# First attention scores: two heads in the two 64-row halves of the array, in place of one head over 128 rows

## The chip, the cores and the metric

The kernel runs on one NeuronCore of a Trainium2 chip. Its time is the device time of one launch, in microseconds (us). The kernel before was timed three times: 705.63 us median (705.37 to 709.05). TensorE (PE in the rows; PEld is its weight load) multiplies, VectorE (DVE) takes the row maxima, ScalarE (ACT) takes exponentials, GpSimd (POOL) does small vector work, and SyncE (SP) issues most DMA transfers.

## The reference, cut to what matters

A block of adaptive layer norm, causal attention with low-rank projections, a low-rank MLP, and a mixture-of-experts layer with the best 2 of 8 experts. B = 8 sequences of S = 512 tokens, D = 128, 16 heads of 8 channels. The change is in the attention alone:

```python
Q = einsum('bsd,dhr,hre->bhse', x, q_U, q_V) + q_b      # K and V in the same way
scores = einsum('bhse,bhte->bhst', Q, K) / sqrt(8)
scores = where(causal, scores, -1e9)
attn = softmax(scores, axis=-1)                          # max over t, exp, divide by the sum
ctx = einsum('bhst,bhtd->bhsd', attn, V)
```

## The kernel before, in words

**Scores twice.** Q and K are each split into three bf16 parts, and the six largest products of parts (PRODUCTS) are stacked on the contraction: 6 x 8 channels = 48 rows for a head (SROWS). The scores are computed twice. The *first scores* (`s1`, lines 1232 to 1250) have queries on the partitions and serve only for the maximum of each query: DVE's reduce_max (`take_max`, line 1669). The negated maxima, again in three bf16 parts, come back over a transpose (line 1254) and DRAM as rows 48 to 50 of the query stack. The *second scores* (`s2`, lines 1257 to 1278) have keys on the partitions, contain the maximum by those three rows, and go through ACT's exp (line 989) into the product with V (`context`, line 1293).

**Groups and halves.** Work goes by groups of four heads, 4 groups to a sequence, 32 groups in all. Of a group's heads j = 0..3, the keys of even j lie on partitions 0 to 63 and those of odd j on 64 to 127 (`k_st[..., g, j // 2, :]`). The query stack `q_st[..., g, j, :]` has a slot for each j over all 128 partitions: head j's rows in its own half, zeros in the other. A first-score product therefore contracts over 128 rows, and the zeros drop the other head. The zeros are written once by ACT (line 972), and rows 48 to 50 are cleared at each load by a block of zero rows in DRAM (`q_d[k, 6]`, lines 534 to 537). The second scores read 51 rows of one half, and issue a product of either half in turn, into two PSUM banks.

**Units.** The first scores of a group are 12 units (`S1_UNITS`), called S0 to S11 here: S0 to S3 hold two heads each for query tiles 0 and 1, S4 to S11 one head each for query tiles 2 and 3. A unit is one *mask product* over 128 rows (line 1245, the identity times an upper triangle of -1e30, 256 columns for two heads or 128 for one) and then one or two *score products* (line 1248) of 128, 256, 384 or 512 columns, all added up in one bank. Even and odd units of a pair (S0 and S1, S2 and S3, ...) hold even and odd heads.

**The ring.** The units go round three PSUM banks (`ps_r`), with a few other results between them in a fixed order (`ring_order`): the transposed maxima M between S3 and S4; per sequence the transpose T of x, the projections K or V between S5 and S6; the projection Q between S7 and S8; the output projection O between S1 and S2; a transpose U after S11. `bank()` makes PE wait until what stood in that bank three places earlier has been taken: for a unit, by DVE's reduce_max.

**A step.** PE's order is written out (`step`, lines 1306 to 1341). Step n does, in this order: s2 units 0 and 1 of group n; the first quarter of group n-1's context; S0 to S3 of group n+3; s2 units 2 and 3; the rest of the context; M; S4, S5; T, K or V where due; S6, S7; Q where due; s2 units 4 and 5; S8 to S11. DVE takes the maxima in the same order, with pieces of layer norms after S3 and S7. Every engine executes its own list in order.

## Time and profile before

| | |
|---|---|
| time, median of 3 runs | 705.63 us |
| the profiled execution | 709.65 us, span 707.9 us |
| PE busy | 628.1 us, 89% |
| DVE busy | 445.9 us, 63% |
| ACT busy | 408.7 us, 58% |
| granted clock, mean over the span | 0.973 |

The profiled execution is 0.6% longer than the median; its own span is 1.7 us shorter than its time. Attention with its 32 groups fills the span from about 42 us to 400 us; behind it come the MLP, the routing and the experts. Busy times are of one execution. A matmul's duration in the rows includes its way through the array, so matmuls that follow each other overlap in the list: the distance between two starts says how long the first kept the array.

### The profile page before, as it was taken

How to read it: one execution, taken by the hardware profiler on the slowest of the kernel's cores; microseconds unless marked ns; L12 is line 12 of the kernel's file. 1: busy time of each engine (PE TensorE's matmuls, PEld its weight loads, DVE VectorE, ACT ScalarE, POOL GpSimd, SP SyncE). 2: the span in 40 equal slices, each digit the busy share in tenths (PEclk: the TensorE clock that was granted, in tenths of full speed). 3: DMA queues.
4: the chain of work that ended last, by engine and by line, in shares of the span. 5: the costliest groups of instructions: out<-in, count | busy, mean ns of one | idle time of the engine just before them, and what ended most of it. 6: DMA issues, size and time to landing. Idle time of an engine off the chain costs nothing.

```text
span 707.9 us, 15411 instructions
## 1 busy us (share of the span) xinstructions
PE 628.1 (89%) x5358; PEld 414.5 (59%) x5389; DVE 445.9 (63%) x1346; ACT 408.7 (58%) x720; POOL 302.0 (43%) x480
## 2 busy tenths in 40 slices
PE   3876899999898989999988977999897999999997
PEld 2542444444354444444434656766666999999993
DVE  4756987878788786777751878777672222222227
ACT  4430767667676757756667475666434555555550
POOL 4331433234342524322323438666671455454452
PEclk9877999999999999999999998999999999999999
DMA  9652233334343432432283411211236687777769
GB/s 199 199 174 69 79 119 114 119 103 149 102 147 103 154 123 99 161 110 81 79 243 109 133 49 54 80 51 50 66 98 193 204 224 222 234 215 229 231 206 330
DMA packets 86125, 100.97 MB, mean 143 GB/s; under 512 B 13008, under 2 KB 68216, under 8 KB 85952
## 3 DMA queue, kind: packets, MB, share of 16 engines
q1 hardware_dynamic: 76896, 87.19, 40.4%
q0 software_dynamic: 4544, 9.45, 3.7%
q10 hardware_dynamic: 4608, 3.35, 1.8%
q8 instruction: 43, 0.70, 0.4%
q14 instruction: 34, 0.28, 0.1%
HBM read 60.28 MB, written 37.57 MB: 138 GB/s over the span
## 4 chain that ended last, share of the span: by engine, by line
PE 51%; DVE 13%; DMA 12%; SPq 7%; ACT 6%; POOL 5%; issue 5%; another core or an unknown queue 0%; POOLq 0%; ACTq 0%; DVEq 0%
PE ps_pv L1293 8%; PE ps_r L1478 7%; PE ps_s L1468 6%; PE ps_r L1248 5%; DVE row_max L1669 5%; DMA arena<-slots_d 5%; PE ps_r L1245 4%; PE ps_pv L1364 4%; POOL slots_d L910 3%; PE ps_s L1276 3%; PE ps_r L1223 2%; PE ps_s L1372 2%; PE ps_s L1272 2%; ACT arena L1081 2%; DMA k_d<-arena_early 1%
## 5 line engine op out<-in xcount | busy, mean ns | idle before, releaser
L1669 DVE TENSOR_REDUCE row_max<-ps_r 128x1 f32<-128x384 f32 (+3 forms) x384 | 206.7, 594 | 66.4 <-PE ps_r L1248 58.5
L989 ACT ACTIVATE arena<-ps_s 128x1024 f32<-128x1024 f32 (+1 forms) x192 | 159.1, 881 | 71.6 <-PE ps_s L1276 70.6
L1245 PE MATMUL ps_r<-later_q,ident_b 128*128 128x128 bf16 (+1 forms) x384 | 91.7, 245 | 23.7 <-DVE row_max L1669 17.0
L956 POOL DMA_INDIRECT y_d<-arena,target x78 | 75.0, 962 | 87.8 <-DVE arena L1878 75.6
L1248 PE MATMUL ps_r<-arena 128*128 128x128 bf16 (+3 forms) x481 | 110.4, 299 | 0.0
L1245 PEld LDWEIGHTS ps_r<-later_q,ident_b 128*128 128x128 bf16 x384 | 36.1, 98 | 83.8 <-DVE row_max L1669 43.0
L1874 DVE TENSOR_TENSOR arena<-ps_r,arena_early 128x256 f32<-128x256 f32 x39 | 16.6, 425 | 107.2 <-PE ps_r L1478 107.2
L1293 PE MATMUL ps_pv<-arena 128*32 128x512 f32 (+3 forms) x1024 | 82.2, 439 | 0.1
L910 POOL DMA_INDIRECT slots_d<-arena,slots x64 | 65.4, 1021 | 18.2 <-issue 17.9
L1276 PE MATMUL ps_s<-arena 51*128 51x256 bf16 (+3 forms) x512 | 59.6, 297 | 0.0
L1478 PEld LDWEIGHTS ps_r<-arena 128*128 128x128 f32 x480 | 58.2, 192 | 1.5
L1248 PEld LDWEIGHTS ps_r<-arena 128*128 128x128 bf16 x512 | 50.9, 99 | 13.7 <-issue 3.3
L1478 PE MATMUL ps_r<-arena 128*128 128x128 f32 x480 | 58.3, 275 | 0.0
L1144 ACT ACTIVATE arena<-ps_s,arena 128x256 f32<-128x256 f32 x120 | 50.4, 471 | 13.5 <-PE ps_s L1468 12.8
L1468 PE MATMUL ps_s<-arena 128*128 128x256 f32 x240 | 56.8, 379 | 0.0
L831 POOL TENSOR_SCALAR neg_part<-row_max 128x16 bf16<-128x16 f32 x32 | 8.4, 261 | 91.4 <-DVE row_max L1669 91.4
L1468 PEld LDWEIGHTS ps_s<-arena 128*128 128x128 f32 x240 | 43.3, 190 | 4.6
L1293 PEld LDWEIGHTS ps_pv<-arena 128*32 128x32 f32 x1024 | 26.7, 109 | 31.4 <-issue 25.2
L1272 PE MATMUL ps_s<-ident_h,lower_k 64*128 64x64 bf16 (+1 forms) x384 | 39.8, 204 | 5.2 <-ACT arena L989 4.7
L770 POOL TENSOR_TENSOR var_eps<-moments,ln_eps 128x4 f32<-128x4 f32 x24 | 4.9, 205 | 82.6 <-DVE moments L1494 82.6
L1102 ACT ACTIVATE arena<-ps_s,cols 128x512 f32<-128x512 f32 x32 | 21.5, 685 | 30.8 <-PE ps_s L1372 30.1
L1272 PE MATMUL ps_s<-ident_h,upper_k 64*128 64x64 bf16 (+1 forms) x384 | 38.6, 197 | 0.0
(236 smaller groups left out, 1122.3 us busy)
## 6 DMA issues: line engine op xcount, KB each, us to landing
arena<-in_ew SPq DMA_DIRECT2D x30, 514.0 KB
ctx_d<-ctx_raw SPq DMA_DIRECT2D x32, 256.0 KB, 3.2
arena<-q_d SPq DMA_DIRECT2D x64, 102.0 KB
arena<-k_d SPq DMA_DIRECT2D x64, 96.0 KB
arena<-slots_d SPq DMA_DIRECT2D x39, 132.0 KB, 3.1
arena_early<-in_ew SPq DMA_DIRECT2D x9, 514.0 KB
arena<-y_d SPq DMA_DIRECT2D x8, 512.0 KB, 5.9
q_d<-arena_early SPq DMA_DIRECT2D x8, 384.0 KB, 2.8
```

Source lines behind the costliest of these rows:

```text
L910: pool.indirect_dma_start(slots_d[:], bass.IndirectOffsetOnAxis(ap=slots[:, c, i:i + 1], axis=0), n3x[:, c, i, :], None).then_inc(scattere ...
L956: pool.indirect_dma_start(y_d[:], bass.IndirectOffsetOnAxis(ap=target[:, k, c:c + 1], axis=0), res[:, k, c, :], None).then_inc(put[k], 16)
L989: act.activation(dst, src, ACT.Exp, scale=SCALE).then_inc(exp_done, 1)
L1144: act.activation(x_hidden[:, k, f], ps_s2[:, 2 * (k % 2) + f // 2, (f % 2) * SLOTS:(f % 2 + 1) * SLOTS], ACT.Relu, bias=x_w[k][:, FF + NF ...
L1245: pe.matmul(diag, ident_b[:], later_q[:].unsqueeze(1).to_broadcast([P, len(js), P]), start=True, stop=False, skip_group_check=True)
L1248: mm = pe.matmul(bnk[:, k * keys:(k + 1) * keys], q_st[b % 2][:, g, j, i * P:(i + 1) * P], k_st[b % 2][:, g, j // 2, 0:keys], start=False, ...
L1272: pe.matmul(banks[half][:, :, at:at + HALF], stationary[whole], near, start=(at == 0), stop=False, skip_group_check=True)
L1276: mm = pe.matmul(banks[j % 2][:, k // 2, :], k_st[b % 2][rows, g, j // 2, kt * P:(kt + 1) * P], q_st[b % 2][rows, g, j, kt * P:S], start=F ...
L1293: mm = pe.matmul(ps_pv[32 * j:32 * j + 32, kt * P:S], v_sb[b % 2][:, kt, GROUPS * j + g, :], probs[:, p % 2, at:at + length], start=(kt == ...
L1468: mm = pe.matmul(ps_s2[:, 2 * (k % 2) + f // 2, (f % 2) * SLOTS:(f % 2 + 1) * SLOTS], x_w[k][:, f * P:(f + 1) * P], tok_t[:, k], start=Tru ...
L1478: mm = pe.matmul(ps_s1[:, k % 2, c * P:(c + 1) * P], x_hidden[:, k, f, c * P:(c + 1) * P], x_w[k][:, FF + f * D:FF + (f + 1) * D], start=( ...
L1669: dve.reduce_max(row_max[:, m % 2, js[0] % 2, j:j + len(js), i], src, AXIS.X).then_inc(max_taken, 1)
```

## The change

A pair of units is now one block of code. PE waits for both banks, does both mask products over 128 rows, and then the score products of the even and the odd head in turn, each over its own 48 rows: the even head in the array's rows 0 to 63, the odd one in rows 64 to 127, into two banks. Each unit still has its own increment of `s1_done`. The query stack loses its zeros: two slots instead of four, loaded as the key stack is, 48 rows at a time; the zero block in DRAM, ACT's two clears and their waits go. The place of everything else in the arena is unchanged. DVE's list is unchanged.

```diff
-        q_st = [first.take(GROUPS, JH, S, dt=BF16) for k in range(2)]
+        q_st = [first.take(GROUPS, 2, S, dt=BF16) for k in range(2)]
+        first.at += GROUPS * 2 * S
...
-                    sp.wait_ge(v_zeroed, 1)
-                    for k in range(2):
-                        sp.dma_start(q_d[k, len(PRODUCTS)].rearrange("p (c s) -> p c s", c=2),
-                                     zeros[:].bitcast(BF16).unsqueeze(1).to_broadcast([P, 2, S // 2])).then_inc(zero_rows, 16)
...
-                                sp.dma_start(q_st[b % 2][HALF * half:HALF * half + QROWS, g, half:JH:2], q_rows[0:QROWS, heads, :])\
+                                sp.dma_start(q_st[b % 2][HALF * half:HALF * half + SROWS, g], q_rows[0:SROWS, heads, :])\
...
-                            sp.dma_start(q_st[b % 2][row:row + MROWS, g, half:JH:2], src[:, half]).then_inc(max_loaded[m % 2], 16)
+                            sp.dma_start(q_st[b % 2][row:row + MROWS, g], src[:, half]).then_inc(max_loaded[m % 2], 16)
...
-                    for stack in q_st:
-                        act.activation(stack[:].rearrange("p g j s -> p (g j s)").bitcast(F32), zeros[:, 0:1].to_broadcast([P, GROUPS * JH * S // 2]), ACT.Copy)\
-                            .then_inc(q_zeroed, 1)
...
-                        for u in units:
+                        for u in units[::2]:
                             i, js = S1_UNITS[u]
-                            n = NS1 * m + u
+                            keys = P * (i + 1)
                             if u == 0:
                                 pe.wait_ge(st_loaded[g], 64 * (b + 1))
-                            bnk = bank("S", n)
-                            keys = P * (i + 1)
-                            diag = bnk[:, 0:len(js) * keys].rearrange("p (j s) -> p j s", j=len(js))[:, :, keys - P:keys]
-                            pe.matmul(diag, ident_b[:], later_q[:].unsqueeze(1).to_broadcast([P, len(js), P]), start=True, stop=False,
-                                      skip_group_check=True)
+                            banks = [bank("S", NS1 * m + u + half)[:, 0:len(js) * keys].rearrange("p (j s) -> p j s", s=keys) for half in range(2)]
+                            for half in range(2):
+                                pe.matmul(banks[half][:, :, keys - P:keys], ident_b[:], later_q[:].unsqueeze(1).to_broadcast([P, len(js), P]),
+                                          start=True, stop=False, skip_group_check=True)
                             for k, j in enumerate(js):
-                                mm = pe.matmul(bnk[:, k * keys:(k + 1) * keys], q_st[b % 2][:, g, j, i * P:(i + 1) * P],
-                                               k_st[b % 2][:, g, j // 2, 0:keys], start=False, stop=True, skip_group_check=True)
-                            mm.then_inc(s1_done, 1)
+                                for half in range(2):
+                                    rows = slice(HALF * half, HALF * half + SROWS)
+                                    mm = pe.matmul(banks[half][:, k, :], q_st[b % 2][rows, g, j // 2, i * P:(i + 1) * P],
+                                                   k_st[b % 2][rows, g, j // 2, 0:keys], start=False, stop=True, skip_group_check=True)
+                                    if k == len(js) - 1:
+                                        mm.then_inc(s1_done, 1)
```

PE's list at S0 to S3 of a group, before (L1245 the mask, L1248 the scores, `later_q` the triangle; in square brackets what the row waits for):

```order
L1245 MATMUL ps_r<-later_q,ident_b 128x256 [waits max_taken,st_loaded1]
L1248 MATMUL ps_r<-arena 128x128 x2
L1245 MATMUL ps_r<-later_q,ident_b 128x256 [waits max_taken]
L1248 MATMUL ps_r<-arena 128x128 x2
L1245 MATMUL ps_r<-later_q,ident_b 128x2x128 [waits max_taken]
L1248 MATMUL ps_r<-arena 128x256 x2
L1245 MATMUL ps_r<-later_q,ident_b 128x2x128 [waits max_taken]
L1248 MATMUL ps_r<-arena 128x256 x2
L1272 MATMUL ps_s<-ident_h,lower_k 128x64 [waits exp_done]
```

The same place now (L1236 the mask, L1241 the scores, L1266 the next s2 unit's first mask):

```order
L1236 MATMUL ps_r<-later_q,ident_b 128x256 [waits max_taken,st_loaded1]
L1236 MATMUL ps_r<-later_q,ident_b 128x256
L1241 MATMUL ps_r<-arena 128x128 x4
L1236 MATMUL ps_r<-later_q,ident_b 128x2x128 [waits max_taken]
L1236 MATMUL ps_r<-later_q,ident_b 128x2x128
L1241 MATMUL ps_r<-arena 128x256 x4
L1266 MATMUL ps_s<-ident_h,lower_k 128x64 [waits exp_done]
```

The masks of a pair stand together in front of its scores, and the wait of S3 (bank of S0) now stands ahead of S2's mask. The second place is S4 to S7 on PE, in a step without a projection between them, before (`ps_s` after it is the next s2 unit):

```order
L1254 MATMUL ps_r<-ident_b,neg_part 48x128 [waits max_taken,max_split]
L1245 MATMUL ps_r<-later_q,ident_b 128x128 [waits max_taken]
L1248 MATMUL ps_r<-arena 128x384
L1245 MATMUL ps_r<-later_q,ident_b 128x128 [waits max_taken]
L1248 MATMUL ps_r<-arena 128x384
L1245 MATMUL ps_r<-later_q,ident_b 128x128 [waits act_emptied]
L1248 MATMUL ps_r<-arena 128x384
L1245 MATMUL ps_r<-later_q,ident_b 128x128 [waits max_taken]
L1248 MATMUL ps_r<-arena 128x384
L1272 MATMUL ps_s<-ident_h,lower_k 128x2x64 [waits exp_done]
```

And now:

```order
L1248 MATMUL ps_r<-ident_b,neg_part 48x128 [waits max_taken,max_split]
L1236 MATMUL ps_r<-later_q,ident_b 128x128 [waits max_taken]
L1236 MATMUL ps_r<-later_q,ident_b 128x128
L1241 MATMUL ps_r<-arena 128x384 x2
L1236 MATMUL ps_r<-later_q,ident_b 128x128 [waits max_taken,act_emptied]
L1236 MATMUL ps_r<-later_q,ident_b 128x128
L1241 MATMUL ps_r<-arena 128x384 x2
L1266 MATMUL ps_s<-ident_h,lower_k 128x2x64 [waits exp_done]
```

S6, which waited only for ACT to take M out of its bank, now also waits for what S7 waits for: that DVE has taken S4.

## Rows read from the trace of the kernel before

**Rows 1.** The page: engines' busy time; one group (busy, mean ns | idle before).

```profile
PE 628.1 (89%) x5358; PEld 414.5 (59%) x5389; DVE 445.9 (63%) x1346; ACT 408.7 (58%) x720; POOL 302.0 (43%) x480
...
L1669 DVE TENSOR_REDUCE row_max<-ps_r 128x1 f32<-128x384 f32 (+3 forms) x384 | 206.7, 594 | 66.4 <-PE ps_r L1248 58.5
```

**Rows 2.** Busy time of each engine in steps of attention (stretch, length, engines, clock).

```profile
256.57:266.52 9.95, 8.91 (x108) 4.41 (x105) 7.52 (x17) 5.71 (x9) 0.99 (x5) 1.00 0.39 125
...
sum 41.18, PE 38.37 PEld 19.47 DVE 29.94 ACT 28.26 POOL 14.29; mean PE 9.59 PEld 4.87 DVE 7.48 ACT 7.06 POOL 3.57
```

**Rows 3.** The chain that ended last, 254 to 264 us, its shares by line.

```profile
by line: DVE row_max L1669 34.3%; PE ps_pv L1293 24.3%; PE ps_r L1245 10.8%; PE ps_r L1248 10.5%; PE ps_s L1276 7.7%; DVE after_n L1540 5.1%; PE ps_s L1272 4.5%; issue 3.8%; PE ps_r L1254 1.7%
```

**Rows 4.** PE in order of time, 254.5 to 258 us (start, duration, what).

```profile
254.54 0.23 PE L1245 MATMUL ps_r<-later_q,ident_b 128*128 128x128 bf16 x1 [0.69 <-DVE row_max L1669]
254.61 0.38 PE L1248 MATMUL ps_r<-arena 128*128 128x512 bf16 x1
254.92 0.20 PE L1272 MATMUL ps_s<-ident_h,lower_k 64*128 64x64 bf16 x2
...
254.99 0.38 PE L1276 MATMUL ps_s<-arena 51*128 51x512 bf16 x2
255.21 0.19 PE L1272 MATMUL ps_s<-ident_h,lower_k 64*128 64x64 bf16 x2
...
255.27 0.38 PE L1276 MATMUL ps_s<-arena 51*128 51x512 bf16 x2
255.58 1.06 PE L1293 MATMUL ps_pv<-arena 128*32 128x512 f32 x8
256.57 0.28 PE L1245 MATMUL ps_r<-later_q,ident_b 128*128 128x256 bf16 x1
256.69 0.28 PE L1248 MATMUL ps_r<-arena 128*128 128x128 bf16 x2
256.81 0.27 PE L1245 MATMUL ps_r<-later_q,ident_b 128*128 128x256 bf16 x1
...
257.49 0.28 PE L1245 MATMUL ps_r<-later_q,ident_b 128*128 128x256 bf16 x1
...
257.92 0.20 PE L1272 MATMUL ps_s<-ident_h,lower_k 64*128 64x64 bf16 x2
```

**Rows 5.** DVE in order of time, the same step.

```profile
257.01 0.43 DVE L1669 TENSOR_REDUCE row_max<-ps_r 128x2 f32<-128x256 f32 x1 [0.73 <-PE ps_r L1248]
260.51 0.56 DVE L1669 TENSOR_REDUCE row_max<-ps_r 128x1 f32<-128x384 f32 x1 [1.04 <-PE ps_r L1248]
...
261.44 1.01 DVE L1669 TENSOR_REDUCE row_max<-ps_r 128x1 f32<-128x384 f32 x2
...
262.89 0.68 DVE L1669 TENSOR_REDUCE row_max<-ps_r 128x1 f32<-128x512 f32 x1
```

**Rows 6.** PE in order of time, S4 to S7 of the same step.

```profile
260.08 0.23 PE L1245 MATMUL ps_r<-later_q,ident_b 128*128 128x128 bf16 x1
260.14 0.33 PE L1248 MATMUL ps_r<-arena 128*128 128x384 bf16 x1
260.31 0.22 PE L1245 MATMUL ps_r<-later_q,ident_b 128*128 128x128 bf16 x1
...
261.12 0.23 PE L1245 MATMUL ps_r<-later_q,ident_b 128*128 128x128 bf16 x1 [0.22 <-DVE row_max L1669]
```

**Rows 7.** PE in order of time, two projections in the two steps behind.

```profile
272.14 1.10 PE L1223 MATMUL ps_r<-arena_early,w_qkv 128*128 128x512 f32 x2 [0.20 <-ACT arena_early L996]
...
277.83 1.11 PE L1303 MATMUL ps_r<-w_out,ctx_n 128*128 128x128 f32 x8
```

**Rows 8.** SP's issues in order of time (start, duration of the issue, what).

```profile
3.75 1.29 SPq L536 DMA_DIRECT2D q_d<-zeros  x2
...
56.11 0.72 SPq L586 DMA_DIRECT2D arena<-q_d  x1
56.88 0.56 SPq L589 DMA_DIRECT2D arena<-k_d  x1
```

More of the change, by code:

```diff
@@ L308, in adaln_block @@
         after_d = dram("after_d", (B, P, S))
-        q_d = dram("q_d", (2, len(PRODUCTS) + 1, P, S), BF16)
+        q_d = dram("q_d", (2, len(PRODUCTS), P, S), BF16)
         k_d = dram("k_d", (2, len(PRODUCTS), P, S), BF16)
@@ L384, in attend @@
             pairs_done, w_qkv_ready, small_done, small_copied = sem("pairs_done"), sem("w_qkv_ready"), sem("small_done"), sem("small_copied")
-            consts, consts2, k_ones, v_ones, q_zeroed = sem("consts"), sem("consts2"), sem("k_ones"), sem("v_ones"), sem("q_zeroed")
+            consts, consts2, k_ones, v_ones = sem("consts"), sem("consts2"), sem("k_ones"), sem("v_ones")
             x_stats, x_moments, x_eps, x_rstd = sem("x_stats"), sem("x_moments"), sem("x_eps"), sem("x_rstd")
@@ L393, in attend @@
             filled = {u: sem("filled_" + u) for u in ("T", "Q", "K", "V", "M", "O", "U")}
-            act_emptied, dve_emptied, zero_rows = sem("act_emptied"), sem("dve_emptied"), sem("zero_rows")
+            act_emptied, dve_emptied = sem("act_emptied"), sem("dve_emptied")
             qk_rest_ready, qk_mid, qk_low = sem("qk_rest_ready"), sem("qk_mid"), sem("qk_low")
@@ L557, in store_stack @@
                                 wait(sp, st_loaded[g], 64 * (b - 1))
-                        dst = (q_d, k_d)[m][b % 2, 0:len(PRODUCTS)].rearrange("k p s -> p k s")
+                        dst = (q_d, k_d)[m][b % 2].rearrange("k p s -> p k s")
                         part = qk_part[:, m]
@@ L577, in load_stack @@
                             wait(sp, k_ones, b + 1)
-                            wait(sp, q_zeroed, b + 1)
-                            wait(sp, zero_rows, 32)
                         wait(sp, s2_done, NS2 * (GROUPS * (b - 2) + g + 1))
@@ L1276, in s2 @@
                             mm = pe.matmul(banks[j % 2][:, k // 2, :], k_st[b % 2][rows, g, j // 2, kt * P:(kt + 1) * P],
-                                           q_st[b % 2][rows, g, j, kt * P:S], start=False, stop=True, skip_group_check=True)
+                                           q_st[b % 2][rows, g, j // 2, kt * P:S], start=False, stop=True, skip_group_check=True)
                         mm.then_inc(s2_done, 1)
```

## The prediction
> **What bounds the kernel now.** I read the page's busy shares first: PE 89%, DVE 63% [rows 1], so the obvious reading is that PE is the bound and that fewer columns on PE mean less time. The same page speaks against it: DVE's maxima, 206.7 us, sat idle for another 58.5 us until first scores came [rows 1]. Then I took the busy times step by step. One step is 9.95 us with PE busy 8.91 and DVE 7.52, and four steps in a row, one sequence, are 41.18 us, with the clock granted in full [rows 2]. Neither engine alone fills a step. The chain of waits says why: in ten microseconds DVE's maxima are 34% of it, the rest is nearly all PE, 24% the context product [rows 3]. PE and DVE hand over to each other. The timelines show where. S0's maximum starts at 257.01, after DVE has idled 0.73, and the mask of S3 starts 0.05 after it ends (257.01 + 0.43 = 257.44, then 257.49): three banks, so S3 waits for S0 [rows 4, 5]. From S4 (260.51) to S8's end (262.89 + 0.68 = 263.57) DVE sets the pace, and in the step before, S11's mask waited 0.69 for S8 in that way [rows 4, 5]. From there PE leads again, through s2, context, S0 to S3, s2, context, to S4. What counts is thus how soon PE delivers the first unit of each stretch, and how soon the last bank comes back, not PE's sum.
>
> **What the change saves on PE.** Score columns per step: 4 products each of 128, 256, 384 and 512 columns make 5,120. Two halves do run side by side: the two 512-column s2 products at 254.99 are followed by the next unit's mask at 255.21, 0.22 later, what one such product takes alone (512 columns at 2.4 GHz are 0.213) [rows 4]. So 2,560 columns go, 1.07 us per step.
>
> **What it adds on PE.** Passing between products of 128 rows and of 64 costs about 0.10: S11's scores start at 254.61, need 0.21, and s2 starts at 254.92; back, 255.27 + 0.21 = 255.48, and the context product starts at 255.58 [rows 4]. Inside one form there is no such gap: 260.14 plus 0.16 for 384 columns, and the next mask at 260.31 [rows 6]. Before, a step passes to s2 three times and back to the masks once, 4 times between those two. After, each of the six pairs goes from masks to scores (6), and goes back to the next pair's mask three times and from s2 once (4), and s2 follows the scores without a gap: 10. Six more, 0.6 us. "Changing tiling mode (not just tile) drains the TensorE", says the Trainium skill (TensorEngine Tiling (Array Packing), Key Properties); the trace agrees, with 0.10 each. PE's own work would shrink by 1.07 - 0.6 = 0.47 us per step.
>
> **What it does to the hand-over.** Each pair has two masks and a drain ahead of its first scores, and waits for both banks before its first mask. Times from S0's mask in the plain step (256.57 = 0).
> - *S0 to S3.* Before, S0's maximum starts at 0.44, ends at 0.87, S3's mask is at 0.92, s2 at 257.92 - 256.57 = 1.35 [rows 4, 5]. After: the two masks of 256 columns end at 0.23 (0.12 for the first after a pause, 0.11 for the next), the drain 0.33, and S0's second score product starts 0.06 later at 0.39. Its maximum starts 0.26 behind that (before: 256.69 + 0.06 = 256.75, and 257.01), at 0.65, and ends at 1.08. S2 and S3 together wait for it: masks from 1.13, drain over at 1.46, two pairs of 256 columns until 1.67, s2 at 1.68. That is +0.33 per step, though PE has less to do.
> - *S4 to S8.* Before, 260.51 - 260.08 = 0.43 from S4's mask to its maximum [rows 5, 6]. After, one more mask (0.05) and the drain (0.10): 0.58. S6 could start its mask at once; now it waits with S7 for S4's maximum: 0.58 + 0.56 + 0.05 = 1.19, and its own maximum starts 0.58 later, at 1.77, where it was 261.44 - 260.08 = 1.36. S8's followed it by 262.89 - 261.44 = 1.45 (two maxima, two pieces of a norm) [rows 5]; that order stays. +0.41.
> - *S10 and S11.* They wait for S8 as S11 did. Mask to s2 was 254.92 - 254.54 = 0.38, after 0.11 + 0.10 + 0.21 = 0.42, +0.04 [rows 4].
>
> Plain step: 0.33 + 0.41 + 0.04 = 0.78 us longer. DVE's shift at S3 is larger (S3's maximum about 0.77 later), but 1.04 of idle before S4 covers it [rows 5].
>
> *Other steps.* With V between S5 and S6, the ring makes S6 wait for S4 and S7 for S5, so the pair waits for S5; DVE gets S6 about 0.7 later and the step is +0.79 by the same sum. With T and Q, PE's path through ACT to Q (it idles 0.20 before Q [rows 7]) is the longer one: +0.33 from the front, 0.08 less PE time for S4 and S5, two more drains around Q, the last +0.04: +0.52 as I work it out. With O between S1 and S3, its 1.1 us [rows 7] covers the wait for S0, so S0 to S3 comes 0.14 earlier, DVE's S2 0.28 later, and behind it S6 0.2 to 0.5 later: +0.45. The 28 steps from the fifth group on: 9 plain x 0.78 = 7.0, 7 with V x 0.79 = 5.5, 5 with T and Q x 0.52 = 2.6, 7 with O x 0.45 = 3.2. Sum 18.3. The groups ahead of them have no context product yet, but the same pairs; those on the chain, about two, give +0.8.
>
> **Cover and given back.** Twice a sequence's reciprocal on DVE waits for a DMA of sums, and later steps give that DMA more time: up to -1.0. GpSimd's split of a group's maxima begins when its S11 is taken, and M is transposed only behind the next group's S3 and most of a context product; ACT idles between exps (58% busy [rows 1]); SP's loads come steps ahead: I put nothing there. If that cover were gone, M would be late and PE would stop ahead of S4 by as much.
>
> **Removed edits.** ACT's two clears lie at the start, where ACT waits for PE afterwards anyway: 0. The two stores of zeros take SP 1.29 us to issue [rows 8] and share the DMA engines with the first weights, which PE waits for: between 0 and -1.3; I take -0.7, half. A q load is issued in 0.72, a k load in 0.56, and the new q load has the k load's form [rows 8]; the first sequence's 8 loads, 4 of them q in a row on the chain: 4 x 0.16 = -0.6, of which about half stays, since a DMA landing follows: -0.3. Together -1.0.
>
> **Sum.** 18.3 + 0.8 - 1.0 - 1.0 = +17.1 us. Against the profiled execution's own 709.65 that is 726.8; on the median of 705.63 it gives 722.7. The profiled execution is 0.6% above the median, so I put the forecast on the median: 722.5.
>
> **Rivals.**
> - *PE is the bound (faster).* If the masks and scores are only PE time and DVE keeps up, a step loses 0.47: 29 steps x 0.47 = 13.6, with the start's -1.0 about 691. For it: PE 89% busy, and halves side by side as shown. Against: the wait of S3 for S0 is there already with three banks, and joining it to S2's cannot shorten it. The Trainium skill gives up to 2x for a contraction of 64 or less (TensorEngine Tiling (Array Packing), Theoretical Speedup), and warns on the same page that PSUM's emptying may become the bottleneck (PSUM Bottleneck); rows 4 show the first for s2 alone, rows 1 the second.
> - *Only half of the waits arrive on the chain.* The place is S4 to S8: where norm pieces on DVE overlap the wait for S6, the 0.41 falls to the 0.15 of the first delivery. Then 0.52 in 21 steps and about 0.35 in the others: 10.9 + 2.5 = 13.4, 719. If S0's wait too is hidden by half (0.17) and so is S4's late delivery (0.08), it is 0.25 per step: 28 x 0.25 = 7, less 1 at the start: 712.
> - *No change.* Needs a drain that costs nothing between masks and scores (weights loaded ahead), which leaves PE 1.07 shorter against the joined waits. Then plain steps are +0.78 - 0.1 for each of the three stretches, and the steps with projections about -0.1: not zero, unless the start gives 1.3 and DVE catches up elsewhere. I get 705 to 709 only with all of them.
> - *The halves don't run side by side* in these banks. Then a pair's scores cost up to 0.21 more: 0.2 at S0 to S3, 0.16 and 0.2 behind: about +0.4 per step, 29 x 0.4 = 12 more, 734. Against: s2 has the same halves and runs side by side [rows 4].
>
> **Chances.** Forecast's own case, 717 to 729: 0.58. Half of the waits, 709.2 to 717: 0.19. Serial halves or a worse knock-on, above 729: 0.08. PE-bound, faster: 0.08. No change: 0.07. A measurement of this kernel tells about 0.5% (3.5 us) from no change. Faster 0.08, same 0.07, slower 0.85. The range leaves out the PE-bound case and the no-change case, and the upper end: 709 to 732.
>
> **What would show it.** In the profile after: (1) the two score products of a pair start together, as s2's do; if they start a full product apart, the serial rival holds. (2) About 0.1 between the end of a pair's second mask and its first score, and 0.1 back; none before s2. (3) S2's mask 1.1 us after S0's instead of 0.46, with the releaser DVE. (4) DVE's idle before maxima grows from 66.4 to over 80 us while PE's busy time falls. (5) Four steps of a sequence take 43.8 instead of 41.2 us. (6) The first group's scores start 0 to 1.3 us earlier. I am wrong if (5) shows less than 42.0, above all if (3) shows S2's mask early, or if DVE starts S0 as early as before.

## The result, and the profile after

The changed kernel takes 763.65 us (median of 10 runs, 757.42 to 767.83); the kernel before, beside it, 707.28 (10 runs, 705.37 to 709.27). The ratio is 1.079 [1.075, 1.082]: slower by 56 us. Slower was forecast, but by 17 us. An eleventh run, of 770.43 us, counts as a slow one and is left out. The profiled execution of after took 758.78 us (span 757.0), 49.1 more than that of before; the accounts below are of these two traces.

First the page of after, the answer to [rows 1]: totals, the granted clock in 40 slices, and three groups.

```profile
PE 633.2 (84%) x5389; PEld 401.8 (53%) x5389; DVE 455.2 (60%) x1346; ACT 401.8 (53%) x718; POOL 301.6 (40%) x480
...
PEclk9855799999899999997997999899999999999999
...
L1663 DVE TENSOR_REDUCE row_max<-ps_r 128x1 f32<-128x384 f32 (+3 forms) x384 | 213.2, 596 | 113.1 <-PE ps_r L1241 112.5
L1236 PE MATMUL ps_r<-later_q,ident_b 128*128 128x128 bf16 (+1 forms) x384 | 64.3, 252 | 78.3 <-DVE row_max L1663 72.6
...
L1241 PE MATMUL ps_r<-arena 48*128 48x384 bf16 (+3 forms) x512 | 73.6, 327 | 0.0
```

DVE waits 46.7 us longer for scores (113.1 against 66.4), though a score product now uses 64 rows beside another. PE's total did not fall, against marker 4: 633.2 against 628.1. And the clock row has 5s and 7s, at the start and in the middle, where the row of before has mostly 9s:

```profile
PEclk9877999999999999999999998999999999999999
```

Then a step of after in order of time, PE and DVE, the answer to [rows 4, 5]. It is a step with V; its front is that of a plain step. S0's mask starts at 323.13.

```profile
322.58 0.61 PE L1287 MATMUL ps_pv<-arena 128*32 128x512 f32 x4
323.13 0.39 PE L1236 MATMUL ps_r<-later_q,ident_b 128*128 128x256 bf16 x2
323.45 0.29 PE L1241 MATMUL ps_r<-arena 48*128 48x128 bf16 x4
324.34 0.38 PE L1236 MATMUL ps_r<-later_q,ident_b 128*128 128x256 bf16 x2 [0.61 <-DVE row_max L1663]
324.65 0.39 PE L1241 MATMUL ps_r<-arena 48*128 48x256 bf16 x4
324.88 0.20 PE L1266 MATMUL ps_s<-ident_h,lower_k 64*128 64x64 bf16 x2
```

```profile
323.77 0.76 DVE L1663 TENSOR_REDUCE row_max<-ps_r 128x2 f32<-128x256 f32 x2 [0.81 <-PE ps_r L1241]
325.08 0.69 DVE L1663 TENSOR_REDUCE row_max<-ps_r 128x2 f32<-128x512 f32 x1 [0.55 <-PE ps_r L1241]
```

Everything foretold of the order is there. Scores start at 323.45 where the two masks end at 323.35: a drain of 0.10. Four 128-column products in two halves are over in the time of two, the halves starting 3 to 4 ns apart. S0's maximum begins 0.64 behind its mask (0.65 foretold, 0.44 before), S2's mask waits for DVE, s2 follows the scores without a gap (324.65 + 0.21 = 324.86, then 324.88). One number is larger: S0's maximum ends at 324.20, and the next mask is not 0.05 but 0.12 behind it, at 324.31 (the row's start, 324.34, is that of the product behind its weight load). The pair waits for two banks, and in the trace one of the two waits is an instruction of its own on PE, from 324.24 to 324.29.

S4 to S7 of a plain step, the answer to [rows 6]: PE, then DVE.

```profile
293.71 0.29 PE L1236 MATMUL ps_r<-later_q,ident_b 128*128 128x128 bf16 x2
293.93 0.34 PE L1241 MATMUL ps_r<-arena 48*128 48x384 bf16 x2
295.01 0.27 PE L1236 MATMUL ps_r<-later_q,ident_b 128*128 128x128 bf16 x2 [0.74 <-DVE row_max L1663]
```

```profile
294.30 1.02 DVE L1663 TENSOR_REDUCE row_max<-ps_r 128x1 f32<-128x384 f32 x2 [0.74 <-PE ps_r L1241]
295.58 1.02 DVE L1663 TENSOR_REDUCE row_max<-ps_r 128x1 f32<-128x384 f32 x2 [0.25 <-PE ps_r L1241]
```

S4's maximum 0.59 behind its mask (0.58 foretold), S6's mask at 1.30 (1.19), S6's maximum at 1.87 (1.77).

What was not foretold is in the windows. The columns are those of [rows 2]: the stretch and its length, the busy time of PE, its weight loads, DVE, ACT and POOL with their instructions, the granted clock (1.00 is full), the DMA engines' share and GB/s. First the stretch from the fifth group's first maximum to the last group's, before and then after:

```profile
84.18:354.90 270.72, 251.81 (x2859) 127.30 (x2885) 212.59 (x520) 182.53 (x264) 95.69 (x203) 1.00 0.35 116
```

```profile
92.73:404.49 311.76, 251.94 (x2884) 117.02 (x2884) 221.47 (x520) 182.46 (x263) 95.49 (x202) 0.94 0.32 103
...
180.07:190.93 10.86, 8.71 (x109) 4.48 (x109) 8.60 (x25) 6.32 (x10) 3.56 (x9) 1.00 0.37 127
230.23:242.66 12.43, 10.29 (x109) 4.71 (x109) 8.60 (x25) 6.44 (x10) 4.20 (x11) 0.86 0.38 124
...
103.21:113.60 10.39, 7.62 (x101) 3.51 (x101) 8.59 (x25) 5.71 (x9) 2.44 (x8) 1.00 0.38 120
...
187.00:197.60 10.60, 7.62 (x101) 3.51 (x101) 8.80 (x29) 5.92 (x10) 2.60 (x8) 1.00 0.41 130
197.80:204.40 6.60, 5.81 (x34) 1.87 (x34) 2.94 (x6) 2.71 (x4) 2.17 (x6) 0.50 0.23 65
```

Before, PE was busy 93% of these 271 us and its clock was full. After, PE is busy 81%, the granted clock is 0.94 on average, and that average is of two levels: in some stretches, as 197.8 to 204.4, it is 0.50 (1.2 GHz), elsewhere 1.00. The second and third row of after are the same kind of step, with V, the same 109 products and the same DVE work: 10.86 us at the full clock and 12.43 with one 3.4 us stretch at the lower one. All stretches at 0.50 in these groups add up to 39.6 us (before: 0), and before the one shown PE had been busy 7.62 of 10.6 us. That alone is no sign of it: in the step from 103.21 PE was busy 7.62 of 10.39 us, and the clock stayed full there and in the next one. In all of these groups none of PE's waits lasted over 2.4 us. The record of the clock agrees here with the products themselves: in the trace of after the bf16 products of 256 or more columns that lie wholly inside the low stretches all take the longer of their form's two durations (0.61 instead of 0.38 us for 512 columns), and of those outside none does.

Where the 49.1 us are, by the first maximum of groups 0, 4 and 31. "Low" is the time at the 0.50 clock in the three stretches between, from 40 us on (a low stretch that opens in the last 2.3 us of a span is not counted). "Groups 4–31" ends at the first maximum of the last group.

| trace | first scores' maximum | fifth group's | last group's | end | low: groups 0–3 / 4–31 / rest |
|---|---|---|---|---|---|
| before | 43.6 | 84.2 | 354.9 | 707.9 | 14.6 / 0 / 13.7 |
| after | 43.5 | 92.7 | 404.5 | 757.0 | 41.6 / 39.6 / 18.5 |

Groups 4 to 31 are longer by 41.1 us, groups 0 to 3 by 8.6, and the rest shorter by 0.5. The steps that had the full clock throughout give the size of the mechanism alone (us, from first maximum to first maximum; of each kind the length that comes again in sequence after sequence, a few early steps are shorter):

| kind | before | after | longer | foretold |
|---|---|---|---|---|
| with V | 9.39 | 10.48 | 1.09 | 0.79 |
| plain | 9.95 | 10.86 | 0.91 | 0.78 |
| with T and Q | 10.84 | 11.41 | 0.57 | 0.52 |
| with O and K | 10.55 | 11.05 | 0.50 | 0.45 |

Sum 3.07 per sequence. The last two sequences have no T and Q; that step, which the prediction counted as plain, goes from 8.80 to 10.02 us (the latter in after_again, a second trace of the changed kernel), 1.22 longer. In all that is some 22 us. The remaining 19 us of the 41.1 I put to the 39.6 us at 1.2 GHz; the run fill, below, tests that.

### The profile page after: what moved, and what is told of

Its sections match the earlier page's. It is cut to its first block, busy times and chain, and to the rows that moved or that the text cites. A ratio compares the mean times of both kernels' runs of the same rounds, so it can differ in the third digit from the quotient of the medians.

```text
span 757.0 us, 15590 instructions
## 1 busy us (share of the span) xinstructions
PE 633.2 (84%) x5389; PEld 401.8 (53%) x5389; DVE 455.2 (60%) x1346; ACT 401.8 (53%) x718; POOL 301.6 (40%) x480
## 4 chain that ended last, share of the span: by engine, by line
PE 60%; DVE 16%; ACT 7%; DMA 6%; issue 5%; POOL 4%; SPq 2%; ACTq 0%; POOLq 0%; DVEq 0%
DVE row_max L1663 10%; PE ps_pv L1287 9%; PE ps_r L1472 8%; PE ps_r L1241 7%; PE ps_s L1462 7%; PE ps_r L1236 7%; PE ps_pv L1358 4%; PE ps_s L1270 3%; POOL slots_d L905 3%; PE ps_r L1215 3%; PE ps_s L1366 2%; ACT arena L1073 2%; DMA arena<-slots_d 2%; DMA arena<-y_d 2%; PE ps_s L1266 1%
## 5 line engine op out<-in xcount | busy, mean ns | idle before, releaser
L1663 DVE TENSOR_REDUCE row_max<-ps_r 128x1 f32<-128x384 f32 (+3 forms) x384 | 213.2, 596 | 113.1 <-PE ps_r L1241 112.5
L1236 PE MATMUL ps_r<-later_q,ident_b 128*128 128x128 bf16 (+1 forms) x384 | 64.3, 252 | 78.3 <-DVE row_max L1663 72.6
L1236 PEld LDWEIGHTS ps_r<-later_q,ident_b 128*128 128x128 bf16 x384 | 24.6, 98 | 143.1 <-DVE row_max L1663 75.7
L1287 PE MATMUL ps_pv<-arena 128*32 128x512 f32 (+3 forms) x1024 | 91.1, 476 | 0.1
L1241 PE MATMUL ps_r<-arena 48*128 48x384 bf16 (+3 forms) x512 | 73.6, 327 | 0.0
L1270 PE MATMUL ps_s<-arena 51*128 51x256 bf16 (+3 forms) x512 | 64.5, 318 | 0.0
L1462 PEld LDWEIGHTS ps_s<-arena 128*128 128x128 f32 x240 | 43.3, 190 | 4.6
L1266 PE MATMUL ps_s<-ident_h,lower_k 64*128 64x64 bf16 (+1 forms) x384 | 40.8, 209 | 2.9 <-ACT arena L981 2.9
L1266 PE MATMUL ps_s<-ident_h,upper_k 64*128 64x64 bf16 (+1 forms) x384 | 39.8, 203 | 0.0
L1358 PE MATMUL ps_pv<-w_fc,arena 128*128 128x128 f32 x256 | 35.5, 305 | 1.6 <-ACT arena L1073 1.6
```

The lines of the kernel that those rows point to most:

```text
L1236: pe.matmul(banks[half][:, :, keys - P:keys], ident_b[:], later_q[:].unsqueeze(1).to_broadcast([P, len(js), P]), start=True, stop=False, s ...
L1241: mm = pe.matmul(banks[half][:, k, :], q_st[b % 2][rows, g, j // 2, i * P:(i + 1) * P], k_st[b % 2][rows, g, j // 2, 0:keys], start=False, ...
L1266: pe.matmul(banks[half][:, :, at:at + HALF], stationary[whole], near, start=(at == 0), stop=False, skip_group_check=True)
L1270: mm = pe.matmul(banks[j % 2][:, k // 2, :], k_st[b % 2][rows, g, j // 2, kt * P:(kt + 1) * P], q_st[b % 2][rows, g, j // 2, kt * P:S], st ...
L1287: mm = pe.matmul(ps_pv[32 * j:32 * j + 32, kt * P:S], v_sb[b % 2][:, kt, GROUPS * j + g, :], probs[:, p % 2, at:at + length], start=(kt == ...
L1358: mm = pe.matmul(ps_pv[:, i * P:(i + 1) * P], hidden[:, k, i * P:(i + 1) * P], w_fc2[:, k, :], start=(k == 0), stop=(k == NF - 1))
```

## The experiments

All times are compared with the kernel before; "low" is as above. The edits of pair128 and before_fill are to the kernel before, all others to the changed kernel. Lines of code are cut where `...` stands.

### Pairing without halves: pair128

The kernel before with the change's order and waits, but every score over 128 rows.

```diff
-                        for u in units:
+                        for u in units[::2]:
 ...
+                            banks = [bank("S", NS1 * m + u + half)... for half in range(2)]
+                            for half in range(2):
+                                pe.matmul(banks[half][:, :, keys - P:keys], ident_b[:], later_q[:]...)
```

> The kernel before with the pairing alone: both waits, both masks, then the two units' scores over all 128 rows with the zeros, so no halves and no drains between masks and scores. Theory 1 (the joined waits and the late first unit of a pair set the step): with S0's mask at 0, S0's maximum starts at 0.23 + 0.11 + 0.26 = 0.60 instead of 0.44, s2 starts at 1.9 instead of 1.35, S6's maximum 0.28 later than before, and the last pair costs 0.3: about +1.1 us in a plain step, 28 steps, +25 to +30 us against before (731 to 737), slower than the kernel before though PE has the same products and no drain. Theory 2 (PE's drains are the cost, the waits are hidden): no drain, same as before, 707. Clock: PE has more columns than in the changed kernel, so if the clock falls because PE is idle, fewer half-clock stretches than there.

746.43 us (744.64 to 747.60), ratio 1.055 [1.047, 1.063], above the 731 to 737 of theory 1 and far from theory 2. A plain step of it, and one of after:

```profile
284.50:295.33 10.83, 8.80 (x105) 4.36 (x105) 8.08 (x18) 5.72 (x10) 1.25 (x6) 1.00 0.34 110
```

```profile
290.45:301.31 10.86, 8.35 (x105) 3.92 (x105) 8.01 (x17) 5.58 (x9) 0.79 (x4) 1.00 0.26 82
```

10.83 us at the full clock, after's 10.86 (with V 10.59 and 10.48, with T and Q 11.54 and 11.41, with O and K 11.07 and 11.05): the pairs and their joined waits by themselves cost as much as the whole change does at the full clock. Halves and drains together take 0.45 us off PE's busy time (0.47 foretold) and next to nothing off the step. That is a balance of two things, as mask64 shows below: the halves do bring the scores sooner, and the drains take it back. The clock separates the two kernels: low 29.6 / 7.3 / 13.7.

### Halves without pairing: single64

Scores over 64 rows, but unit by unit with their own waits; masks over 128 rows.

```diff
-                        for u in units[::2]:
+                        for u in units:
 ...
+                            rows = slice(HALF * (js[0] % 2), HALF * (js[0] % 2) + SROWS)
+                                mm = pe.matmul(bnk[...], q_st[b % 2][rows, g, j // 2, ...], k_st[b % 2][rows, g, j // 2, 0:keys], ...)
```

> The changed kernel with its scores in 64-row halves, but unit by unit as before: each unit waits for its own bank, masks over 128 rows, then scores in its half alone. Twice the drains (24 more than before in a step less the 4 that were there), nothing side by side, no joined wait. Theory 1: S0 to S3 about +0.55 us, S4 +0.10, S8 +0.1, last unit 0: about +0.75 us in a plain step, +20 us against before at full clock (727). Theory 2 (drains count by their sum): 20 more x 0.1 = 2.0 us per step, 29 steps, +58 us (765).

753.42 us (752.23 to 760.49), 1.067 [1.058, 1.077], between the two theories. Steps at the full clock: plain 10.54, with V 10.70, with O and K 11.78. PE in a plain step:

```profile
287.94:298.48 10.54, 10.46 (x106) 5.00 (x105) 7.91 (x18) 5.71 (x10) 1.56 (x7) 1.00 0.36 115
```

PE is busy 10.46 of 10.54. Without a neighbour at its side a 64-row product saves nothing, and each unit has a drain into its scores and one out. PE's busy time in the step is 1.55 us more than before's 8.91; the 1.04 us in which PE stood before are used up, and the step is 0.59 longer. Here PE is the bound. So the drain's price is real; the changed kernel has 10 in a step where this one has 24. Low in groups 4 to 31 is 13.7 us, although PE is busy 99% of them and no wait of PE there is longer than 0.65 us.

### One wait for a pair: one_wait

The changed kernel, but of a pair's two waits on the same counter only the later is issued.

```diff
-                            banks = [bank("S", NS1 * m + u + half)... for half in range(2)]
+                            later_bank(NS1 * m + u)
+                            banks = [ring("S", NS1 * m + u + half)... for half in range(2)]
```

> The changed kernel with one wait per pair where both banks were last held by units: the later unit's count implies the earlier one's. In the changed kernel the mask starts 0.12 us after DVE's maximum ends instead of 0.05, since a second wait makes an instruction of its own. Theory 1: 0.07 less at each of up to three joined waits per step, 28 steps: -4 to -6 us against the changed kernel (758). Rival (the gap is the wake-up of an engine, not the instruction): same within 0.5%.

Its front, PE and DVE:

```profile
331.39 0.39 PE L1254 MATMUL ps_r<-later_q,ident_b 128*128 128x256 bf16 x2
...
332.51 0.39 PE L1254 MATMUL ps_r<-later_q,ident_b 128*128 128x256 bf16 x2 [0.52 <-DVE row_max L1681]
```

```profile
332.03 0.76 DVE L1681 TENSOR_REDUCE row_max<-ps_r 128x2 f32<-128x256 f32 x2 [0.80 <-PE ps_r L1259]
```

S2's mask is 1.12 behind S0's, where the changed kernel has 1.21; of these 0.09 some 0.02 is lost again before the scores. At the full clock every kind of step is shorter: plain 0.07 (10.79), with T and Q 0.08 (11.33), with O and K 0.14 (10.91), with V 0.22 (10.26). The total doesn't tell: 759.92 us (753.74 to 763.98), 1.071 [1.061, 1.081], lies 4 us below the changed kernel's median (758 expected), with ranges that overlap. Its profiled groups 4 to 31 take 314.6 us, with 58.0 low instead of 39.6. The second wait is thus shown as a cost in the steps, and in the total the clock's share outweighs it.

### More work for PE where it waits: fill

The changed kernel, with the first mask of S2, S6 and S10 multiplied 5, 8 and 14 times more than needed. The result is the same; PE works where it stood. The fill needs the even unit's bank, so each pair has one more wait.

```diff
+FILL = {2: 5, 6: 8, 10: 14}
 ...
+                                for again in range(fill_of(u)):
+                                    pe.matmul(even[:, :, keys - P:keys], ident_b[:], later_q[:]..., start=True, stop=True...)
```

> The changed kernel with PE kept busy in its longest waits: ahead of the pairs S2/S3, S6/S7 and S10/S11, once the even unit's bank is free, the even unit's mask is written 5, 8 and 14 times more (0.53, 0.43 and 0.75 us), each a fresh start that the real mask overwrites; the result is unchanged. Theory C (the half-clock stretches come from PE idling in the joined waits, and cost about 19 us in the steps with a context product and some more ahead of them): the clock is 1.00 through attention, the steps fall to their full-clock lengths, 30 to 40 us of the 56 stay: 735 to 745. Rival (the clock falls for another reason, such as fewer rows at work, or costs nothing on the chain): no change in the half-clock stretches, and 764 or slower by what the fills delay.

750.08 us (744.38 to 753.21), 1.061 [1.053, 1.069]: PE does more and the kernel is faster than the changed one, by 13.6 us. It is still 5 us above the 735 to 745 expected: the low stretches of the start stay (28.0 us), and the fills delay some steps. The same groups as above:

```profile
93.27:392.66 299.39, 287.42 (x3613) 158.49 (x3613) 220.62 (x520) 182.57 (x264) 95.63 (x203) 1.00 0.33 106
```

PE busy 96%, clock full in all of them, 299.4 us instead of 311.8. Steps at the full clock are no shorter than after's; those with O are up to 0.7 longer, those with V 0.2. Step by step, ten steps of after are 17.3 us shorter here: the nine that hold low clock, and one at the full clock behind them (group 18, 13.20 us), whose 1.3 us may have another cause. The other steps are 5.0 longer, together 12.4 less. So the clock's share in groups 4 to 31 is 16 to 19 us. This is the run on which the second half of the explanation rests.

### The same work added to the kernel before: before_fill

```diff
+                            for again in range(10 if u == 10 else 0):
+                                pe.matmul(diag, ident_b[:], later_q[:]..., start=True, stop=True...)
```

> The kernel before with S10's mask written ten times more ahead of it (0.53 us of PE work, all 128 rows, where PE is ahead of DVE). Its clock is full in the steps anyway, so nothing changes there; in the first four groups it may end some of the 14.6 us at half clock. Theory C: 703 to 707, the same or up to 0.5% faster. Rival (the fill delays S10 and S11): 710.

711.73 us (708.0 to 715.29), 1.0045 [1.002, 1.007]. Not the 703 to 707 of theory C; the rival, a delay, is nearer. In its trace groups 4 to 31 take 272.8 us instead of 270.7, with the clock full in both, and groups 0 to 3 take 38.3 instead of 40.5, with 9.7 us low instead of 14.6. Filling has no gain of its own where the clock is full anyway.

### Masks in halves too: mask64

Paired, one wait, and each mask as two 64-row halves with a wider identity: no change of form between masks and scores.

```diff
+                            for k in range(2):
+                                for half in range(2):
+                                    whole = slice(HALF * half, HALF * half + HALF)
+                                    pe.matmul(banks[half][:, :, keys - P:keys], ident_w[whole, ...], (lower_k, upper_k)[k][whole]..., start=(k == 0)...)
```

> The changed kernel with one wait per pair, and the masks in the halves too: instead of one mask product over 128 rows per unit, two over 64 rows each (the two halves of the triangle), the even unit's in the upper and the odd unit's in the lower half, so that masks and scores stay in one form and no drain stands between them. Theory 1 (joined waits and the delay of a pair's first unit): a plain step loses the drains on the hand-over, about 0.1 in each of four places, and keeps the joined waits: 10.3 to 10.4 us at full clock where the changed kernel has 10.86 and the kernel before 9.95, so +10 us against before at full clock, and half-clock stretches come on top since PE has still less to do: 722 to 735. Theory 2 (drains alone are the cost): back at 707 or below.

Steps at the full clock as expected: plain 10.37, with V 9.63.

```profile
330.19:340.56 10.37, 7.79 (x117) 3.98 (x117) 8.01 (x18) 5.71 (x10) 1.60 (x7) 1.00 0.42 128
```

Against one_wait (10.79 and 10.26), which differs only in the masks' form, the drains around the masks thus cost 0.42 of a plain step and 0.63 of one with V; against pair128 the halves without drains save 0.46 and 0.96, of which one_wait's 0.07 and 0.22 are the second wait's. What is left above before, 0.42 and 0.24, is the order and the joined waits with halves. The total, 743.56 us (739.96 to 747.68), 1.050 [1.044, 1.056], lies above the range, and again the low stretches are the difference: 42.8 / 45.9 / 13.7.

### The same, unit by unit: mask64_single

Halves for masks and scores, but no pairs: each unit waits only for its own bank.

```diff
-                        for u in units[::2]:
+                        for u in units:
 ...
+                            for k in range(2):
+                                pe.matmul(into[:, :, keys - P:keys], ident_w[whole, ...], (lower_k, upper_k)[k][whole]..., start=(k == 0)...)
```

> As mask64 in its masks and scores, but unit by unit in the order and with the waits of the kernel before: no joined wait, no drain; an odd unit's masks may run beside the even unit's scores, since they lie in the other half. Theory 1: S0's maximum starts 0.11 later than before, S3's scores end about 0.1 later, S4 0.05 later, the last unit the same: +0.1 to +0.2 us a step, +3 to +5 us against before (710 to 713) if the clock stays full. Theory C on top: PE has 1 us less to do in a step and idles more while DVE sets the pace, so some half-clock stretches may come: up to 725. Rival (PE is the bound after all, once drains and joined waits are gone): 9.95 falls towards 9.2, 690 to 700.

726.10 us (724.76 to 728.21), 1.026 [1.022, 1.030], just above the 725 that was the upper end expected. Without drains and without joined waits nearly all of the full-clock loss is gone: plain steps 10.12 (before 9.95), with O and K 10.61 (10.55), and the late ones are shorter than before's (8.69 against 8.80). Here halves of successive units do overlap, even across the two kinds of score. PE again:

```profile
337.10 0.23 PE L1243 MATMUL ps_r<-lower_k,ident_w 64*128 64x128 bf16 x1 [0.22 <-DVE row_max L1668]
337.11 0.23 PE L1271 MATMUL ps_s<-ident_h,lower_k 64*128 64x128 bf16 x1
```

S7's mask, which had waited for DVE, and the first mask of s2, in the other half, start 0.01 apart. The low stretches stay, 42.3 / 22.6 / 20.5, the same groups at 0.96:

```profile
87.99:371.25 283.26, 258.42 (x3208) 133.73 (x3206) 216.12 (x520) 182.17 (x263) 93.96 (x199) 0.96 0.34 110
```

### Filling again, and the start: single_fill, warm_fill, warm_single

single_fill is mask64_single with S10's first mask ten times more. warm_fill is fill, and warm_single is single_fill, with other products in the first three groups, before a pair's (every second unit's) wait, into a bank that nobody reads (in warm_fill in place of the fills of these groups, in warm_single beside them):

```diff
+                            if m < 3 and u in WARM:
+                                for again in range(WARM[u] + (16 if m == 0 and u == 0 else 0)):
+                                    pe.matmul(ps_s2[:, 3, :]..., ident_b[:], later_q[:]..., start=True, stop=True...)
```

> mask64_single with the first of S10's two masks written ten times more ahead of it (0.53 us of PE work in one half, where S10 is a microsecond ahead of DVE). Theory C (the 22.6 us at half clock among the steps with a context product, and what stands ahead of them, are what separates 726 from 711; PE's idle time brings them): few or no half-clock stretches behind the fifth group, steps as in mask64_single at full clock (9.54 with V, 10.12 plain, 8.69 late), 712 to 716. Rival (64-row products do not count as work for the clock): half-clock stretches stay, 724 or slower.

> The kernel fill (the changed kernel with PE kept busy in its waits), with other fills in the first three groups: ahead of each pair two or three products of 512 columns into a bank that is not yet in use, and 16 more ahead of the first pair, where PE waits for the first loads. Question: do the 9 us by which the fifth group starts late in fill (93.3 against 84.2 us) come from the clock? Theory C: the half-clock stretches between 44 and 93 us shrink from 28 us to under 14 and the fifth group's S0 comes at 86 to 90 us, 736 to 740 in all. Rival (the joined waits and the new drains on a path that is nearly all PE there): stretches shrink, and the fifth group's S0 stays at 92 us or later: 742 to 746.

> single_fill (masks and scores in 64-row halves, unit by unit, S10's mask repeated) with two products of 512 columns into an unused bank ahead of every second unit of the first three groups, and 16 more ahead of the first. In single_fill the fifth group's S0 was at 91.1 us with 51 us at half clock ahead of it. Theory C: the fifth group's S0 at 84 to 88 us, 716 to 721 in all. Rival: no earlier than 90 us, 725 or more.

| kernel | us | ratio | first / fifth / last group's first maximum | low: 0–3 / 4–31 / rest |
|---|---|---|---|---|
| mask64_single | 726.10 | 1.026 | 43.3 / 88.0 / 371.3 | 42.3 / 22.6 / 20.5 |
| single_fill | 725.86 | 1.024 [1.022, 1.026] | 44.0 / 91.1 / 366.6 | 51.1 / 4.7 / 23.9 |
| warm_single | 718.27 | 1.012 [1.007, 1.016] | 47.4 / 85.0 / 364.9 | 3.6 / 6.8 / 23.9 |
| fill | 750.08 | 1.061 | 43.9 / 93.3 / 392.7 | 28.0 / 0 / 6.8 |
| warm_fill | 743.35 | 1.049 [1.042, 1.056] | 47.9 / 90.0 / 387.7 | 7.5 / 0 / 13.7 |

The clock columns are those of the profiled executions; warm_single's took 724.3 us, 6 more than its median. single_fill brought groups 4 to 31 to 275.4 us, 4.7 more than before, with the low stretches nearly gone, as expected; its added products are 64-row ones, which speaks against the rival that those don't count for the clock. The total, 712 to 716 expected, did not move: in this trace the fifth group came 3.1 us later than in mask64_single, and what follows the last group's first maximum took 358.8 us instead of 353.0. The low clock explains the first in part; why the rest was slower is not shown. The warm kernels show what the start's low clock costs. Their first scores come 3.4 to 4.0 us later, since the added products stand ahead of them, yet the fifth group comes 3.3 (warm_fill) and 6.1 us (warm_single) earlier than in the same kernel without them. For warm_single all was as expected (84 to 88 us, 716 to 721 in all); warm_fill's fifth group came at the late end of the 86 to 90 expected, and its total is 3 us above 740. The start, two windows of the same groups, fill and then warm_fill:

```profile
46.00:93.00 47.00, 35.82 (x293) 19.60 (x293) 31.02 (x71) 12.60 (x20) 10.54 (x24) 0.75 0.27 87
```

```profile
47.00:90.00 43.00, 36.28 (x274) 15.35 (x272) 31.71 (x73) 12.30 (x20) 10.15 (x24) 0.96 0.28 88
```

With about as much busy time of PE, and so more columns, the start takes 4 us less at 0.96 than at 0.75. No version of the change beats the kernel before; warm_single, the nearest, is 1.2% behind.

### The changed kernel once more: after_again

> The changed kernel once more, for a second trace of it: the step lengths at full clock must repeat to 0.05 us (10.48 with V, 10.86 plain, 11.41 with T and Q, 11.05 with O and K), the half-clock stretches need not lie in the same steps. Theory C: each half-clock stretch of 3.4 us lengthens its step by 1.5 to 2 us. Rival (what a step loses is fixed by its place in the program): the same steps are long again.

766.90 us. The full-clock steps repeat to 0.01 (10.48, 10.86, 11.41, 11.05); the stretches at 1.2 GHz add to 52.1 us in groups 4 to 31, which take 316.5. They touch 11 of the 27 steps, in after 9, and 7 of these are the same steps. So the mechanism's share is fixed by the program; the clock's share varies (after's runs spread over 10 us, before's over 4), but its place is in large part the program's too, as the rival said.

## Why the prediction failed

Direction right, size off by a factor of three; the range (709 to 732) missed. The step that failed is the sum: it priced the time that PE needs at a lower clock at nothing. By its own steps:

- **What bounds the kernel, PE and DVE handing over to each other:** right. pair128 loses as much at the full clock by the order alone, with PE's products unchanged, and PE-bound (691) is refuted: PE's busy time fell by the 0.45 us per step that were foretold, and the step did not. (The prediction reads [rows 1] as a sign that emptying the banks is the bottleneck; they show DVE waiting for PE.)
- **Halves side by side, the drains:** right (0.10 forward, 0.09 back). The rival of serial halves is refuted.
- **S0 to S3, S4 to S8:** the mechanism right, the term mis-sized. The sum let a mask start 0.05 behind DVE's end; a pair's second wait makes it 0.12. one_wait gives that back, 0.07 in a plain step and 0.22 in one with V, and what it leaves above before is near the forecast (plain, with V, with T and Q, with O and K): 0.84, 0.87, 0.49 and 0.36 against 0.78, 0.79, 0.52 and 0.45. The late steps without T and Q, put at 0.78, became 1.22 longer; why was not separated. In all 22 us instead of 18.3. "Half of the waits" and "no change" are refuted by the same table.
- **The start, -1.0:** nearly nothing came. PE's first mask starts at 42.54 instead of 42.97 us, and the pair's second mask ahead of the first scores, at the low clock, takes most of it back: first maximum 43.5 against 43.6.
- **The first groups, +0.8:** measured +8.6. The handed-over time alone doesn't explain it; the low clock is there for most of it: 41.6 us against 14.6, and the warm kernels get 3.3 to 6.1 us of the fifth group's lateness back though they start later.
- **The sum itself, the step that failed.** It took each duration from a step at the full clock and put the added waits behind them, as if PE's clock stayed full whatever PE does. [rows 2] showed 1.00 in a kernel that kept PE busy 93% of these groups; the change leaves it at 81%, and that the clock could fall was priced neither as a term nor as a rival. 16 to 19 us in groups 4 to 31 are of this cause and, as the warm kernels suggest, most of the 8 in the start. The page of before already had the warning: the 8, 7 and 7 at the start of its clock row, 14.6 us at 0.50 ahead of the fifth group, where DVE and PE also wait for each other. Marker 4 was wrong for the same reason: PE's columns fell, but at the lower clock they took longer.

Against marker 5, four steps were to take 43.8 us instead of 41.2; at the full clock the lengths of the table add to 43.8 (10.48 + 10.86 + 11.41 + 11.05). So the marker alone would have confirmed the prediction, while the total was off by three. A marker for the clock was missing.

**What stays open.** What decides whether the clock falls. It is not the busy share over these groups alone: pair128 had 84% (253.30 of 301.42 us) and 7.3 us low, mask64_single 91% and 22.6, single64 99% and 13.7. Nor is it one long wait: single64's longest was 0.65 us. fill and single_fill show that work in the waits keeps the clock up; that idling alone makes it fall is not shown. Whether it is the length of the waits, their place in the program (7 of 9 steps came again), or the kind of product, no run here separates.

## What to carry to other kernels

Where two engines hand banks to each other, count when the first unit of a batch is delivered and which bank the batch waits for; columns saved on an engine that then stands gain little, and joining two waits always gives the later one (plus, here, 0.07 us for the second). When a change takes work from a fully clocked TensorE or makes it wait more, price the time at its lower clock as a rival before trusting any sum of durations from the kernel before. Products of 64 rows did best here in one form with their masks and with their own waits: the two together took the ratio from 1.079 to 1.026.

## What the runs showed of the hardware

- With two waits ahead of a pair's mask, its weight load starts 0.12 us behind the end of DVE's maximum (after); with one, 0.05 (before, one_wait).
- Going from products of 128 rows to products of 64 leaves 0.10 us, going back 0.09 (before and after, between the end of the streamed columns and the next start); in single64, with 24 of these in a step, PE was busy 10.46 of 10.54 us.
- The granted clock can read full where products run at half rate. In single64, 46 to 92 us, it reads 1.00:

```profile
46.00:92.00 46.00, 45.32 (x184) 16.84 (x182) 32.71 (x71) 12.61 (x20) 11.16 (x26) 1.00 0.28 89
...
63.07 0.61 PE L1241 MATMUL ps_r<-arena 48*128 48x512 bf16 x1
63.61 0.29 PE L1237 MATMUL ps_r<-later_q,ident_b 128*128 128x128 bf16 x1
```

  A 512-column score is followed by the next mask 0.54 us later: 0.43 at 1.2 GHz plus the drain; at 2.4 GHz it would be 0.31. Of the 82 products of 256 and more columns between 40 us and the fifth group's first maximum, 80 take the longer duration. The trace has no record of the clock before 92.5 us, and the view gives 1.00 where there is none. Behind 92.5 us, and in all other traces, record and durations agree. So single64 ran nearly all of this part at 1.2 GHz, with PE busy 45.32 of 46 us, and its fifth group came at 93.3 us, as late as in kernels whose record shows the low clock there.
- Adding work to TensorE made a kernel faster by 13.6 us (fill against after), and slowed another by 0.45% (before_fill).
- TensorE lost its full clock with no wait over 2.4 us (after, 39.6 us low), and even with no wait over 0.65 us (single64, 13.7 us low).
- 64-row products of two different kinds of score, in opposite halves, started 0.01 us apart though one of them had waited (mask64_single, 337.10 and 337.11).
